# One tile in eight of a residual, and the picking of rows, on ScalarE and GpSimd instead of VectorE

### Which function is being tuned?

```python
x = x + conv(_ln_c(x))                 # gram = xf xf^T / N; w @ (gram @ xf)
t = tokens(x)                          # (16, 16384, 128)
n = _ln_t(t)
probs = softmax(n @ gate_w.T + gate_b, axis=1)          # over the 16384 tokens
vals, idx = top_k(probs.transpose(0, 2, 1), 8)          # 8 tokens for each expert
pooled = einsum('bked,bke->bed', n[idx], vals)          # weighted sum of the 8 rows
out = experts(pooled)                  # two layers with GELU between
t = t + scatter_add(idx, vals * out)
```

### What does the change do?

`tokens` leaves out tile 7 of a chunk. ScalarE scales that tile from PSUM into a buffer `part7` (`scale_part7`), and GpSimd adds it to the residual (`add_part7`) between the two halves of its scaling of the chunk before. The statistics of the second half wait for this addition, and the next convolution into the same bank waits for ScalarE. For all images but the last two the picks leave VectorE: each is now two instructions on GpSimd and a summing ScalarE instruction, one pick a chunk, in eight chunks (from `PICKED` = 23, the eighth chunk of the next image, on), and the two parts that follow the picks, `choose_rows` and `choose_weights`, come at `ROWS` = 31 instead of 25. GpSimd also adds the eight weighted rows down to two, so that `pool_rows` has two products where it had eight.

```diff
 RP = 20
 FIRST = -AHEAD
 PICK = 18
+PICKED = 23
+ROWS = 31
 FETCH = 33
 TAKEN = 41
 TURN = 48
...
 
             return (t - offset) // NG if t >= offset and (t - offset) % NG == 0 and (t - offset) // NG < B else None
 
+        def part_at(b, n):
+
+            if b >= B - 2 or n < 3:
+                return b * NG + PICK + n
+            return b * NG + ROWS + n - 7 if n >= 7 else None
+
+        def pick_at(b, k):
+
+            return b * NG + PICKED + k if b < B - 2 else None
+
         def chain_width(t):
             return 24 if is_gather_chain(t) else 16
 
...
                     if t in (238, 242, 246, 250, 255):
                         load_w((238, 242, 246, 250, 255).index(t))
                     sp.wait_ge(x2T_ready, 2 * t + 2)
+                    sp.wait_ge(tile7_ready, t + 1)
                     store_tok(t)
-                b = at(t, PICK + 8)
-                if b is not None and b < B - 1:
-                    sp.wait_ge(rows_ready, b + 1)
-                    sp.dma_start(rowd[b], R_all[:, b, :]).then_inc(rows_stored, 16)
+                for b in range(B - 1):
+                    if t == part_at(b, 8):
+                        sp.wait_ge(rows_ready, b + 1)
+                        sp.dma_start(rowd[b], R_all[:, b, :]).then_inc(rows_stored, 16)
                 for b in range(B):
                     if t == taken_at(b) and b < B - 1:
                         keep_rows(b)
...
                                              ALU.mult, ALU.mult)
                 ins.then_inc(z2_ready, 1)
 
+            def add_part7(a):
+                pool.wait_ge(part7_ready, a + 1)
+                pool.tensor_tensor(Y[:, a % RY, 7, :], Y[:, a % RY, 7, :], part7[:, :], ALU.add).then_inc(tile7_ready, 1)
+
             def gather(b, k):
                 if b == B - 1:
                     pool.wait_ge(rows_ready, B + k // 2)
...
                 pool.wait_ge(rows_kept, 16 * (b + 1))
                 for k in range(2 * part, 2 * part + 2):
                     ins = pool.tensor_scalar(G[:, k, :], G[:, k, :], rw[:, k:k + 1], 1.0, ALU.mult, ALU.mult)
+                settle(ins)
+                if part >= 2:
+                    q = 2 * part - 4
+                    ins = pool.tensor_tensor(G[:, q:q + 2, :], G[:, q:q + 2, :], G[:, q + 4:q + 6, :], ALU.add)
+                    settle(ins)
                 if part == 3:
-                    ins.then_inc(u_ready, 1)
+                    pool.tensor_tensor(G[:, 0:2, :], G[:, 0:2, :], G[:, 2:4, :], ALU.add).then_inc(u_ready, 1)
+
+            def pick_one(b, k):
+                pool.wait_ge(table_ready, b + 1)
+                pool.wait_ge(pick_taken, pos0(b * K + k))
+                settle(pool.tensor_scalar(junk[:, :], iota[:, :], posf[:, k:k + 1], 1.0, ALU.is_equal, ALU.mult))
+                pool.tensor_tensor(junk[:, :], junk[:, :], rtab[:, :], ALU.mult).then_inc(pick_ready, 1)
 
             for t in range(FIRST + 2, LAST + 1):
                 if has_chain(t - 1):
...
                     root(t - 1)
                 if has_after(t - 1):
                     scale_x2(t - 1, 0)
+                if has_after(t):
+                    add_part7(t)
                 if has_after(t - 1):
                     scale_x2(t - 1, 1)
                 for b in range(B):
...
                     for k in range(K):
                         if t == fetched_at(b, k):
                             gather(b, k)
+                        if t == pick_at(b, k):
+                            pick_one(b, k)
 
             def scatter_patch(b, k):
                 if k == 0:
...
                                          scale=pr[:, t % RP, 4 * h + i:4 * h + i + 1])
                 if tiles[-1] == 3:
                     ins.then_inc(z_ready[h], 1)
+
+            def scale_part7(a):
+
+                act.wait_ge(conv_done, 2 * a + 2)
+                act.wait_ge(x2T_ready, 2 * a + 2)
+                act.wait_ge(tile7_ready, a)
+                act.activation(part7[:, :], bank[1][:, 384:512], ACT.Copy, scale=pr[:, (a - 18) % RP, 7:8]
+                               ).then_inc(part7_ready, 1)
 
             def softmax_part(a):
 
...
                     copy_xT(u, 1)
                 if border and has_after(t - 3):
                     softmax_part(t - 3)
+                if has_after(t):
+                    scale_part7(t)
                 if 0 <= t + GRAM + 1 < NCH:
                     norm_z(t + GRAM + 1, 0, (0, 1, 2, 3))
+                for b in range(B):
+                    for k in range(K):
+                        if t - 1 == pick_at(b, k):
+                            act.wait_ge(pick_ready, b * K + k + 1)
+                            act.activation(junk[:, :], junk[:, :], ACT.Copy, accum_out=R_all[:, b, k:k + 1]).then_inc(pick_taken, 1)
                 b = at(t, PICK + 2)
                 if b is not None:
                     act.wait_ge(shift_ready, b + 1)
...
             def tokens(a, h):
 
                 dve.wait_ge(conv_done, 2 * a + h + 1)
-                for i in range(4 * h, 4 * h + 4):
+                for i in range(4 * h, 4 * h + 4 - h):
                     tile = Y[:, a % RY, i, :]
                     ins = dve.scalar_tensor_tensor(tile, bank[h][:, (i % 4) * 128:(i % 4 + 1) * 128],
                                                    pr[:, (a - 18) % RP, i:i + 1], tile, ALU.mult, ALU.add)
...
 
             def stats_x2(a, h):
                 dve.wait_ge(x2T_ready, 2 * a + h + 1)
+                if h == 1:
+                    dve.wait_ge(tile7_ready, a + 1)
                 for i in range(4 * h, 4 * h + 4, 2):
                     ins = dve.bn_stats(st[:, a % 2, 4 + i // 2, :], Y[:, a % RY, i:i + 2, :].rearrange("p i c -> p c i"))
                 return ins
...
                 dve.tensor_scalar(ia[:, :], cidx[:, par, :], T - 1, 6, ALU.bitwise_and, ALU.logical_shift_left)
                 settle(dve.tensor_scalar(cidx[:, par, :], cidx[:, par, :], 7, None, ALU.logical_shift_right))
                 settle(dve.tensor_tensor(rtab[:, :], ia[:, :], base[:, :, :].rearrange("p k a -> p (k a)"), ALU.add))
-                settle(dve.tensor_tensor(rtab[:, :], rtab[:, :], cidx[:, par, :], ALU.add))
+                dve.tensor_tensor(rtab[:, :], rtab[:, :], cidx[:, par, :], ALU.add).then_inc(table_ready, 1)
+                dve.wait_ge(table_ready, b + 1)
 
             def pick(b, k0):
                 for k in range(k0, k0 + 2):
...
                     dve.tensor_copy(RU_all[:, b, k0:k0 + 2], R_all[:, b, k0:k0 + 2]).then_inc(rows_ready, 1)
 
             def choose_rows(b):
+                if b < B - 2:
+                    dve.wait_ge(pick_taken, K * (b + 1))
                 if b < B - 1:
                     dve.tensor_copy(RU_all[:, b, :], R_all[:, b, :]).then_inc(rows_ready, 1)
                 dve.wait_ge(e16_ready, b + 1)
...
                     ins.then_inc(st_ready, 1)
                 parts = (choose_top, choose_shift, choose_table, lambda b: pick(b, 0), lambda b: pick(b, 2),
                          lambda b: pick(b, 4), lambda b: pick(b, 6), choose_rows, choose_weights)
-                for n, part in enumerate(parts):
-                    b = at(t, PICK + n)
-                    if b is not None:
-                        part(b)
+                for b in range(B):
+                    for n, part in enumerate(parts):
+                        if t == part_at(b, n):
+                            part(b)
                 for b in range(B):
                     if t == taken_at(b) + 2:
                         weigh_means(b)
...
                 if a % NG == 0 and h == 0:
                     pe.wait_ge(bt_copied, a // NG + 1)
                 pe.wait_ge(x2T_ready, pos0(2 * (a - 1) + h + 1))
+                if h == 1:
+                    pe.wait_ge(part7_ready, a)
                 for i in range(4):
                     ins = pe.matmul(bank[h][:, i * 128:(i + 1) * 128], X[:, a % RX, h, i * 128:(i + 1) * 128], BT[:, :],
                                     start=True, stop=True)
...
                 pe.wait_ge(pooled_ready, b)
                 pe.wait_ge(u_ready, b + 1)
                 pe.wait_ge(wt_ready, b + 1)
-                for k in range(K):
+                for k in range(2):
                     pe.matmul(GM[:, 256:256 + E], G[:, k, :], fold[:, :], start=(k == 0), stop=False)
                 ins = pe.matmul(GM[:, 256:256 + E], wt[:, 0:1].to_broadcast([128, 128]), fold[:, :], start=False, stop=True)
                 ins.then_inc(pool_rows_done, 1)
```

More of the change, by code:

```diff
@@ L64, in build @@
         G = sb("G", [128, K, 128])
+        part7 = sb("part7", [128, C])
         pooled = sb("pooled", [128, E + 1, B])
@@ L143, in build @@
         conv_done = sem("conv_done")
+        part7_ready = sem("part7_ready")
+        tile7_ready = sem("tile7_ready")
         xT_done = sem("xT_done")
@@ L168, in build @@
         shift_ready = sem("shift_ready")
+        table_ready = sem("table_ready")
+        pick_ready = sem("pick_ready")
+        pick_taken = sem("pick_taken")
```

### Where does the old version spend its time?

How to read it: one execution, slowest core, us unless ns; L and a number is a source line. 1 busy time by engine, 2 the same in 40 slices (tenths; PEclk the granted TensorE clock), 3 DMA queues, 4 the chain that set the end, 5 groups by cost and what they waited for, 6 DMA issues and landing times.

```text
span 2698.7 us, 53906 instructions
## 1 busy us (share of the span) xinstructions
PE 2160.4 (80%) x16934; PEld 1840.4 (68%) x16934; DVE 2095.9 (78%) x6290; ACT 1625.4 (60%) x4712; POOL 1400.5 (52%) x4144
## 2 busy tenths in 40 slices
PE   8999999999999999999999999864625544544455
PEld 7888888878888788887887878643325434543444
DVE  6999999999999999999999999974515534553432
ACT  7888887888888888888888888532302212221221
POOL 3666767667676676766767667775021112111210
PEclk9999999999999999999999999986767767776777
DMA  4544545544455455444455445446769999999999
GB/s 169 177 157 157 165 159 163 162 160 157 160 162 162 160 157 163 161 161 160 159 165 161 157 160 162 163 151 208 270 231 409 412 404 404 404 405 405 392 404 407
DMA packets 212012, 614.15 MB, mean 228 GB/s; under 512 B 18704, under 2 KB 21072, under 8 KB 178832
## 3 DMA queue, kind: packets, MB, share of 16 engines
q1 hardware_dynamic: 186128, 459.68, 48.0%
q10 hardware_dynamic: 17408, 134.22, 12.1%
q0 software_dynamic: 8192, 16.79, 2.8%
HBM read 324.31 MB, written 286.33 MB: 226 GB/s over the span
## 4 chain that ended last, share of the span: by engine, by line
DVE 35%; PE 26%; DMA 21%; POOL 7%; issue 5%; ACT 4%; SPq 1%; DVEq 0%; POOLq 0%; ACTq 0%
DVE Y L647 10%; DMA Y<-row_scratch 8%; DVE st L654 7%; PE bank L888 6%; DVE st L639 6%; DMA out_dram<-Y 6%; PE bank L919 6%; DMA tok_scratch<-Y,RU_all 5%; DVE cidx L671 4%; PE bank L927 4%; PE bank L896 3%; DVE cand L669 3%; POOL F L418 3%; PE bank L904 3%; ACT F L514 2%
## 5 line engine op out<-in xcount | busy, mean ns | idle before, releaser
L418 POOL TENSOR_SCALAR F<-Y,pr 128x128 f32<-128x128 f32 x2048 | 722.7, 373 | 26.6 <-POOL pr L411 0.3
L514 ACT ACTIVATE F<-Y,pr 128x128 f32<-128x128 f32 x1984 | 608.2, 393 | 4.4 <-POOL pr L411 4.4
L647 DVE SCALAR_TENSOR_TENSOR Y<-bank,pr,Y 128x128 f32<-128x128 f32 x2048 | 571.2, 342 | 44.8 <-PE bank L888 31.8
L888 PE MATMUL bank<-BT,X 128*128 128x128 f32 x4096 | 531.3, 279 | 61.2 <-DVE Y L647 61.2
L1039 PE MATMUL bank<-ident,X 128*128 128x128 f32 x2048 | 299.2, 317 | 330.2 <-DVE Y L869 121.5
L888 PEld LDWEIGHTS bank<-BT,X 128*128 128x128 f32 x4096 | 488.9, 193 | 82.7 <-DVE Y L647 82.2
L1039 PEld LDWEIGHTS bank<-ident,X 128*128 128x128 f32 x2048 | 283.7, 167 | 345.9 <-DVE Y L869 125.0
L919 PE MATMUL bank<-F 128*128 128x128 f32 x4096 | 501.7, 276 | 1.1 <-ACT F L514 0.9
L606 ACT ACTIVATE Y<-bank 128x512 f32<-128x512 f32 x256 | 142.3, 599 | 596.6 <-PE bank L1039 379.4
L919 PEld LDWEIGHTS bank<-F 128*128 128x128 f32 x4096 | 477.4, 192 | 6.5 <-ACT F L514 3.8
L654 DVE BATCH_NORM_STATS2 st<-Y 128x6 f32<-128x256 f32 x1024 | 388.3, 421 | 9.9
(11 more groups left out here) (129 smaller groups left out, 1960.3 us busy)
## 6 DMA issues: line engine op xcount, KB each, us to landing
X<-in_x_dram SPq DMA_DIRECT2D x256, 512.0 KB, 4.2
tok_scratch<-Y SPq DMA_DIRECT2D x256, 512.0 KB, 2.8
X<-tok_scratch SPq DMA_DIRECT2D x64, 2048.0 KB, 17.9
out_dram<-Y ACTq DMA_DIRECT2D x64, 2048.0 KB, 14.7
X<-in_L_ffn_weight_dram SPq DMA_DIRECT2D x20, 1024.0 KB, 8.7
kept_scratch<-G SPq DMA_DIRECT2D x16, 512.0 KB, 4.0
Y<-in_L_ffn_weight_dram SPq DMA_DIRECT2D x8, 1024.0 KB, 11.7
Y<-kept_scratch SPq DMA_DIRECT2D x10, 512.0 KB, 28.1
```

Of the source, the lines that this page charges most:

```text
L418: ins = pool.tensor_scalar(z2[:, (2 * a + h) % 3, i % 4, :], Y[:, a % RY, i, :], pr[:, a % RP, 8 + i:9 + i], 1.0, ALU.mult, ALU.mult)
L514: ins = act.activation(zT[:, w % 2, 4 * h + i, :], Y[:, w % RY, 4 * h + i, :], ACT.Copy, scale=pr[:, t % RP, 4 * h + i:4 * h + i + 1])
L647: ins = dve.scalar_tensor_tensor(tile, bank[h][:, (i % 4) * 128:(i % 4 + 1) * 128], pr[:, (a - 18) % RP, i:i + 1], tile, ALU.mult, ALU.add)
L888: ins = pe.matmul(bank[h][:, i * 128:(i + 1) * 128], X[:, a % RX, h, i * 128:(i + 1) * 128], BT[:, :], start=True, stop=True)
```

### How fast was the old version?

| | before |
|---|---|
| time, median of 3 | 2698.66 us (2697.73 to 2699.65) |
| profiled execution, its own time; span of its trace | 2700.55 us; 2698.7 us |
| busy: TensorE, VectorE, ScalarE, GpSimd | 2160.4, 2095.9, 1625.4, 1400.5 us |
| VectorE's residual tiles, 2048 of them | 571.2 us, 342 ns each |
| GpSimd's scaling of tokens, 2048 tiles | 722.7 us, 373 ns each |
| VectorE's picks, 120 between 200 and 1800 us | 41.6 us, and 10.0 us for reading their sums |
| GpSimd's wait for ScalarE's seed, 228 between 200 and 1800 us | 184.8 us |
| ScalarE's wait for VectorE's best logit in the chunk at 1000 us | 0.58 us |
| ScalarE's wait for their places in that chunk | 0.66 us |
| ScalarE's copy of four tiles of x (`copy_xT`), mean | 590 ns |
| GpSimd's two variance instructions in that chunk | 0.22 and 0.33 us |
| the eight products of a `pool_rows` in the chain at 1057.63 us | 1.73 us |

### What was expected?

The prediction took a ring through ScalarE and GpSimd, lengthened by GpSimd's extra work, as the bound. Terms of 2, 3 and 7 us less 1.3 and 3 made about 7.5 an image, times 15 some 110: 2810 us (2725 to 2880).

### What happened to the run time?

New time over old: 1.081, so slower.

The kernel became slower: 2918.2 us (median of 4 runs, 2917.21 to 2919.51) against 2699.15 us, a ratio of 1.081 with a 95% interval of 1.0791 to 1.0829, or 219 us. Nearly all of it arose in the chunks: from the first chunk's store to the last's the kernel takes 1988.1 us where it took 1771.2, 217 us more. An image in the middle of the run takes 126.8 us (one picking chunk's addition to that of the next image, 1002.67 to 1129.44 us) where it took 112.2 (a residual at 993.14 us, the same one of the next image at 1105.33), so 14.6 us more. The first image takes no longer, the second 7.5 us and the one before the last 18.9 us longer; that 15 times 14.6 us is 219 us holds only as an average.

The account below looks back on a forecast made before the run.

Parts of the forecast that it names:

- a ring through ScalarE and GpSimd: In each chunk, ScalarE's and GpSimd's lists follow one another before the next seed, so all extra GpSimd work lengthens the turn.
- VectorE would be relieved: In the chunks, one residual tile (about 0.28 us a chunk) and eight picks an image leave VectorE.
- A turn without extra work: One chunk's ring: ScalarE about 3.75 us and GpSimd 2.5 with handoffs, 6.25 us, just under TensorE's 6.48.
- The gathering chunks, two of them with a pick: About 2 us an image more in gathering chunks, 3 in the two with gather and pick.
- The picking and pooling chunks: Chunks with picks, weighing and folding: about 7 us an image more; those of pooling come to 8 to 9.6 us.
- A pick: In a picking chunk, a pick on GpSimd adds about 0.95 us to the turn.
- The border between two images: Six of eight pooling products fewer on TensorE, put at 1.3 us an image less.
- slack between the engines: Over an image, some 3 us taken off the sum of the added times.

### Why was the prediction right in direction and wrong in size?

The forecast was 2810 us, 111 more, from a ring through ScalarE and GpSimd that the moved tile closes; measured were 219 more. The main cause of the slowdown is that GpSimd's list has become the path: with the tile's addition in it, and in a ring with ScalarE, a chunk away from an image's border now lasts about 6 us plus all of GpSimd's extra work in that chunk. The chunk with two weighings, two folding additions and a pick takes 9.62 us, 3.63 of them extra work, where it took 6.48; one with a pick alone takes 7.32, 1.32 of them extra. With the moved tile alone the kernel took 2778.35 us, 80 more than before, with picks and folding alone 2740.82, 42 more; the remaining 97 us arise only from both together. With all the work kept but the ring opened (the addition one iteration later, the statistics not waiting for it and leaving tile 7 out) it took 2835.7: about 82 of the 219 us were the ring's closing. The other 137 stay with the ring open, where GpSimd's own list is the path through most of an image; they also hold a wait that this order brought with it, 21 us between 200 and 1800 us.

Point by point:

- That VectorE would be relieved and the kernel gain nothing by it: right. VectorE is busy for 82 us less, and waits 272 us for GpSimd's addition between 200 and 1800 us.
- That a ring closes, and that extra GpSimd work lengthens it one for one: right. A turn without extra work was put at 6.25 us; a chunk with a gather shows 7.26 with about 1.2 of gather, so about 6.0, and the two chunks above show the same without their extras.
- The gathering chunks, two of them with a pick, at 5 us an image: measured 4.8.
- The picking and pooling chunks at 7 us an image: measured 9.2. A pick had been put at 0.95 us from GpSimd's 0.37 us scaling, but its comparison alone takes 0.72 us, and from the start of a pick to the variance behind it pass 1.32 us (1031.21 to 1032.53). Six picks of 0.37 us more make these 2.2 us.
- The border between two images at 1.3 us less, from the six products that folding the rows saves TensorE: measured 0.7 more. The 1.3 us do come back there (16.97 us for the border's two steps without folding, 15.66 with it). But with the tile alone moved these steps take 15.91 us where they took 14.99, so the ring costs 0.9 there; and the choice of rows and weights, which was moved to the same place, together with the last pick costs the 1.1 from 15.91 to 16.97.
- 3 us an image taken off "for slack between the engines": this step failed, and it is the largest miss. The forecast gave no reason for the term, and there was no such slack to give back: the picking chunks pay all of their extra work on top of 6.0 us, and no stretch came out more than 0.2 us below what was put for it. In a ring a delay has nowhere to be made up.

So the failed terms are the slack (3 us an image), the pick (2.2) and the border (2.0), less the 0.2 by which gathering was put too high: together the 6.9 us an image from 7.7, which the forecast's terms add up to (it said about 7.5), to the 14.6 measured. Multiplying by 15 images was a good average, no more: the first image takes no longer than before, the one before the last 18.9 us longer.

GPSIMD Engine Reference of the Trainium skill, section 3.1, has about 2.6 cycles an element for an addition of two tensors on GpSimd, as against one on VectorE. The trace agrees: from 455 ns for 128 elements to 729 for 256 it is 2.1 ns an element, or 2.6 cycles at the 1.2 GHz that the page gives.

Could VectorE and GpSimd also have slowed each other's instructions? Not by the rows: VectorE's residual tiles took 342 ns each before and 340 after, GpSimd's scaling 373 and 371. Perfetto Trace Analysis of the Trainium skill, section "Optimizing Scalar/DVE Operations", warns that moving work between the two may not help because they share a read port into SBUF; here it didn't help, but those durations show no such contention.

### What carries over to other kernels?

Before work is moved to an idle engine, ask what will now wait for it in the same turn of the pipeline: follow each new wait back until it meets itself, and add up the lists of all engines on the way. An engine with half its time free (GpSimd, 52% busy before) can still be the path at once if its list in the dense chunks is longer than the step (8.0 and 8.7 us against 6.48 with picks and folding alone), so sum by chunk and not over the image. And take no discount for slack in a ring: if the path goes round through in-order lists within one iteration, every microsecond put into it is paid; let the result be consumed an iteration later, or leave the work where it was.

### What did the runs show of the hardware?

GpSimd's comparison of a table with a scalar took twice its scaling, with the same shapes and both with one scalar per partition (each also multiplies by a constant 1.0). The groups of instructions after, 200 to 1800 us (count; busy us, mean ns; idle before):

```profile
L437 POOL TENSOR_SCALAR F<-Y,pr 128x128 f32<-128x128 f32 x1620 | 572.9, 371 | 21.0 <-POOL pr L430 0.2
...
L443 POOL TENSOR_TENSOR Y<-Y,part 128x128 f32<-128x128 f32 x203 | 92.4, 455 | 134.3 <-ACT part L562 134.3
L479 POOL TENSOR_SCALAR junk<-iota,posf 128x128 f32<-128x128 f32 x104 | 75.1, 722 | 4.2
```

371 ns for the multiplication and 722 for the comparison. VectorE did comparison, product and sum in one instruction of 347 ns and a reading of 83; on GpSimd and ScalarE the same pick is an instruction of 722 ns, one of 456 and a summing one on ScalarE.
